# Attention searches packed into shared banks, side copies moved to ScalarE and GpSimd, output projection spread

## The chip, the cores and the metric

The kernel runs on one core of one Trainium2 chip. The metric is device time in microseconds of a whole execution. The kernel before took 1240.12 us (median of three runs, 1236.19 to 1240.14). A profiled execution of it took 1239.26 us; its trace spans 1237.2 us from the first instruction to the last.

## The reference, cut to what matters

The program is a block of three layers over x of 4 sequences, 1024 tokens and 256 channels, all in float32:

```python
x = x + 0.5 * ffn(layernorm(x))     # 8 experts, one per token
x = x + attn(layernorm(x))
x = x + 0.5 * ffn(layernorm(x))

# attn: 16 heads of 16 channels, causal
k, q, v = proj(W_key), proj(W_query), proj(W_value)        # each scaled by 256 ** -0.5
scores = einsum('bhqd,bhkd->bhqk', q, k) * 16 ** -0.5
scores = where(causal, scores, -inf)
out = einsum('bhqk,bhkd->bhqd', softmax(scores), v)
out = einsum('bto,po->btp', heads_joined(out), W_proj) * 256 ** -0.5
```

Only `attn` is touched. A softmax needs each query's largest score before its exponentials.

## The kernel before, in words

The stages follow each other: mixture of experts, projection to q, k and v (`project`), attention (`attend`), mixture again, and the last sum. The attention works in 16 groups: 4 sequences of 4 groups, 4 heads in each. A group has 12 steps (t = 0 to 11), one per tile of 128 keys by up to 512 queries: four for the first half of the queries (512, 384, 256, 128 of them), eight for the second (five of 512, then 384, 256, 128). In a step TensorE makes the transposed scores of two pairs of heads (`s_ps`, line 1548), ScalarE takes their exponentials (1379), GpSimd clears the part above the diagonal in the eight diagonal tiles (1362, steps 0 to 3 and 8 to 11), and one step later TensorE weighs the values with them (`sum_ps`, 1533). ScalarE copies the finished sums of a half (1370, `sums_t`).

q and k are split into three bf16 parts and stand as 96 rows; three more rows of q carry the negative of each query's largest score. So the largest scores of the next group must be known one group ahead. This *search* is side work that runs between the main matmuls. One search takes 128 queries of one head and up to 512 keys: a matmul into a bank (843), a mask of the diagonal block added by a second matmul (847), and a reduction by VectorE (853). A group has 48 of them, 12 per head, with 128, 256, 384 or 512 keys. Behind the last one VectorE splits the maxima into three bf16 parts (`split_top`, 1410 to 1416), TensorE transposes them (`rows`, 1498), and three small DMAs put them into q (`send_rows`, 1322).

Other side work goes through the same three banks (`side`, used in turn): `turn` transposes the sums of a half back (1503), and VectorE divides them (reciprocal 1439, multiplication 1441, into `ao`); `turn_ao` transposes a block of 128 tokens of `ao` (1509, copied by VectorE at 1447); `project` multiplies it with the output weights (1514) and VectorE adds it to x (1451). What stands at which step is worked out by `side_work` (1282): four searches a step, the other half's `turn` at step 2, this half's at step 7, and the eight `turn_ao` and `project` of a sequence at steps 3 to 11 of the first group of the next sequence. In a step the first two items come after the first pair of scores, the third after the second pair, the rest after the weighing. Every bank is handed back on VectorE, by one semaphore `side_used` that counts all uses in order. TensorE, VectorE, ScalarE and GpSimd each work through their instructions in the order in which they are written.

## Time and profile before

| what | value |
|---|---|
| median of three runs | 1240.12 us |
| profiled execution, its span | 1239.26 us, 1237.2 us |
| TensorE (PE) busy, matmuls | 995.4 us (80%), 6549 |
| VectorE (DVE) busy | 886.1 us (72%) |
| ScalarE (ACT) busy | 553.2 us (45%) |
| GpSimd (POOL) busy | 426.7 us (34%) |
| searches' reductions (L853, into `side`) | 720, 359.6 us |

PE is TensorE, PEld its loading of weights, which overlaps the matmuls, DVE VectorE, ACT ScalarE, POOL GpSimd. Busy time is not use: a matmul counts until its results are written, though the next one starts long before. So the starts say more than the durations. A row `x2` stands for two instructions merged. The mean of a stage hides its parts, so stretches are asked for one by one.

### The profile page before, as it was taken

To read this page: it belongs to the slowest core of one execution; us is meant where nothing else is said; L and a number is where in the kernel's file an instruction comes from. 1 tells how busy PE (TensorE), PEld (TensorE's weight loads), DVE (VectorE), ACT (ScalarE), POOL (GpSimd) and SP (SyncE) were. 2 spreads that over 40 slices of the span, in tenths; PEclk is the share of its full clock that TensorE was granted. 3 is DMA by queue.
4 is the path that set the end of the run, shared out by engine and by line. 5 is a ranking of instruction groups with operands and counts; after the bars stand their busy time and mean duration, and the time that the engine had idled before them with its cause. 6 is when DMAs were issued, how large, how long until landed. Compare 5 with 4: busy or idle time off the path is not lost. (4 is left out here: it accounts for less than half of the span.)

```text
span 1237.2 us, 22919 instructions
## 1 busy us (share of the span) xinstructions
PE 995.4 (80%) x6549; PEld 596.4 (48%) x6550; DVE 886.1 (72%) x2171; ACT 553.2 (45%) x913; POOL 426.7 (34%) x682
## 2 busy tenths in 40 slices
PE   4519999927886699999999999999986526999960
PEld 2218787726764234444444444444423315777750
DVE  6775666637898588887888788888824885666644
ACT  3514444315543456654666456654663212444420
POOL 2744655533333122221222112212221653666640
PEclk9659999968998799999999999999998866999995
DMA  8712222232874944441454344440000732222118
GB/s 293 227 32 87 64 64 67 60 110 107 285 248 182 170 76 70 71 70 27 63 71 70 50 68 70 70 70 19 19 2 27 257 124 64 66 62 65 62 49 271
DMA packets 91202, 121.58 MB, mean 98 GB/s; under 512 B 11088, under 2 KB 61296, under 8 KB 90864
## 3 DMA queue, kind: packets, MB, share of 16 engines
q1 hardware_dynamic: 78640, 95.85, 32.7%
q0 software_dynamic: 7488, 20.46, 5.4%
q10 hardware_dynamic: 4992, 4.22, 1.0%
q8 instruction: 46, 0.75, 0.3%
q14 instruction: 36, 0.29, 0.1%
HBM read 76.32 MB, written 43.78 MB: 97 GB/s over the span
## 5 line engine op out<-in xcount | busy, mean ns | idle before, releaser
L853 DVE TENSOR_REDUCE top_scores<-side 128x1 f32<-128x128 f32 x720 | 359.6, 551 | 75.3 <-PE side L847 58.7
L1379 ACT ACTIVATE p_v<-s_ps 128x1024 f32<-128x1024 f32 (+3 forms) x384 | 300.5, 814 | 223.0 <-PE s_ps L1548 220.9
L1362 POOL TENSOR_SCALAR_AFFINE_SELECT p_v<-p_v 128x256 f32<-128x256 f32 x256 | 103.6, 408 | 439.0 <-ACT p_v L1379 438.7
L843 PE MATMUL side<-k,q 96*128 96x128 bf16 x720 | 217.1, 330 | 20.3 <-DVE top_scores L853 8.9
L1548 PE MATMUL s_ps<-q,k 99*128 99x512 bf16 (+3 forms) x768 | 188.7, 329 | 7.0 <-ACT p_v L1379 3.5
L1533 PE MATMUL sum_ps<-p_v,v 128*32 128x512 f32 (+3 forms) x1536 | 165.4, 502 | 1.6 <-POOL p_v L1362 1.5
L843 PEld LDWEIGHTS side<-k,q 96*128 96x128 bf16 x720 | 67.7, 96 | 190.7 <-DVE top_scores L853 145.0
L644 ACT CAST h_high<-h_cols 128x256 fp32r<-128x256 f32 x156 | 63.4, 407 | 155.4 <-DVE h_cols L696 144.8
L696 DVE TENSOR_SCALAR h_cols<-h_cols_ps,b_t 128x128 f32<-128x128 f32 x312 | 88.0, 344 | 61.8 <-PE h_cols_ps L761 61.7
L847 PE MATMUL side<-mask,ident_bf 128*128 128x128 bf16 x480 | 104.7, 221 | 0.0
L597 POOL DMA_INDIRECT x_rows<-xn_tok,x_token x78 | 78.3, 1003 | 63.9 <-POOL x_token L588 56.5
L605 POOL DMA_INDIRECT y_tok<-y_rows,y_token x78 | 77.6, 994 | 64.3 <-POOL y_token L588 63.5
L735 PE MATMUL y_ps<-w,h_high 128*128 x312 | 93.0, 329 | 2.1 <-ACT h_high L644 2.1
L448 POOL TENSOR_TENSOR w_rest<-raw,w 128x512 f32 (+1 forms) x56 | 71.5, 1314 | 62.7 <-DMA raw<-in_L_ffn_W_dram 34.1
L1548 PEld LDWEIGHTS s_ps<-q,k 99*128 99x128 bf16 x768 | 62.0, 99 | 42.8 <-ACT p_v L1379 14.4
L735 PE MATMUL y_ps<-w_rest,h_high 128*128 x312 | 82.2, 282 | 0.0
L676 DVE TENSOR_TENSOR x_rest<-x_cols_ps,x_high 128x256 fp32r<-128x256 f32 x78 | 33.1, 424 | 66.4 <-ACT x_high L631 66.1
L735 PE MATMUL h_ps<-w,x_high 128*128 x156 | 68.2, 437 | 3.3 <-DVE x_rest L676 2.0
L472 PE MATMUL turned<-ident,xn 128*128 128x128 f32 x128 | 29.1, 387 | 47.7 <-DVE xn L317 47.5
L977 POOL TENSOR_TENSOR p_parts<-p_rest,p_parts 128x512 bf16<-128x512 f32 x32 | 38.8, 1226 | 73.8 <-ACT p_parts L998 73.8
L735 PEld LDWEIGHTS y_ps<-w,h_high 128*128 128x128 f32 x312 | 58.3, 187 | 11.1 <-issue 2.7
L735 PE MATMUL h_ps<-w,x_rest 128*128 x156 | 62.5, 401 | 0.0
(190 smaller groups left out, 1675.1 us busy)
## 6 DMA issues: line engine op xcount, KB each, us to landing
raw<-in_L_ffn_W_dram SPq DMA_DIRECT2D x64, 256.0 KB, 3.7
q<-q_parts SPq DMA_DIRECT2D x96, 128.0 KB, 4.6
k<-k_parts SPq DMA_DIRECT2D x96, 128.0 KB, 7.4
xn_tok<-xn SPq DMA_DIRECT2D x16, 512.0 KB, 4.1
v_rows<-p_v SPq DMA_DIRECT2D x16, 512.0 KB, 7.5
v<-v_rows SPq DMA_DIRECT2D x16, 512.0 KB, 9.6
q_parts<-p_parts SPq DMA_DIRECT2D x8, 768.0 KB, 3.6
k_parts<-p_parts SPq DMA_DIRECT2D x8, 768.0 KB, 4.3
```

Of the source, the lines that this page charges most:

```text
L448: nc.gpsimd.tensor_tensor(weight_part(k.w1_rest, k.w2_rest, i * 2 + u, n), raw[slot][:].rearrange("p (c n) -> p c n", c=high.shape[1]), hi ...
L597: nc.gpsimd.indirect_dma_start(out=x_rows[u][:], out_offset=None, in_=k.xn_tok, in_offset=bass.IndirectOffsetOnAxis(ap=x_token[u][:], axis ...
L605: nc.gpsimd.indirect_dma_start(out=k.y_tok, out_offset=bass.IndirectOffsetOnAxis(ap=y_token[u][:], axis=0), in_=y_rows[u][:], in_offset=No ...
L696: last = nc.vector.tensor_scalar(h_cols[u][:, c, :], h_cols_ps[:, c, :], k.b1_t[:, bass.ds(e * KH + c, 1)], 0.0, ALU.add, ALU.max)
L735: last = nc.tensor.matmul(out, left, right.rearrange("p a n -> p (a n)"), start=start and n == 0, stop=stop and n == len(passes) - 1)
L843: last = nc.tensor.matmul(bank[:, 0:keys], q[0:LANES, hd, i * P:(i + 1) * P], kk[0:LANES, hd, h * HALF:h * HALF + keys], start=True, stop= ...
L847: last = nc.tensor.matmul(bank[:, keys - P:keys], k.ident_bf[:], k.mask[:], start=False, stop=True)
L853: return nc.vector.reduce_max(k.top[:, h, hd, i:i + 1], bank[:, 0:keys_sought(i, h)], AX_X)
L1362: nc.gpsimd.affine_select(out=probs[t % 2][:, p, :, 0:P], in_=probs[t % 2][:, p, :, 0:P], compare_op=ALU.is_ge, fill=0.0, base=0, pattern= ...
L1379: nc.scalar.activation(probs[t % 2][:, p, :, 0:n], s_ps[p][:, :, 0:n], ACT.Exp).then_inc(probs_made[p], 1)
L1533: last = nc.tensor.matmul(sum_ps[hd * V_PAD:(hd + 1) * V_PAD, HALF - n:HALF], v[g % 2][:, j, hd, :], probs[t % 2][:, hd // 2, hd % 2, 0:n] ...
L1548: last = nc.tensor.matmul(s_ps[p][:, a, 0:n], kk[g][:, p * 2 + a, j * P:(j + 1) * P], q[g][:, p * 2 + a, first:first + n], start=True, sto ...
```

## The change

Searches with few keys share a bank: four heads with 128 keys, or two with 256, go side by side, with one mask matmul for all and one reduction that gives several results. 48 searches a group become 38. ScalarE copies the row transposes, the turned sums (into `back`) and the transposed output blocks out of their banks, right behind the first exponential of the step or at its end; VectorE takes the reciprocal from `back`, and GpSimd multiplies. Each bank has a semaphore of its own, since two engines hand banks back now. A table `TURN_AO_AT` places the eight output blocks: two at steps 8 and 10 of the sequence's own last group, six at every other step of the next group, each projected one step after its transpose. The projection stage keeps single searches.

```diff
--- before
+++ after
@@ -45,13 +45,30 @@
-AHEAD = 16
-LOOK = (4,) * 12
-LOOK_FIRST = (0, 4) + (6,) * 4 + (7,) * 2 + (6,) * 3 + (4,)
...
-SEARCHES = [(hd, i, h) for hd in range(GROUP) for i in range(SEQ_BLOCKS) for h in range(i // HB + 1)]
+SINGLES = [([(hd, i, h)], min(HALF, (i + 1) * P - h * HALF))
+           for hd in range(GROUP) for i in range(SEQ_BLOCKS) for h in range(i // HB + 1)]
...
+def packed_searches():
+
+    units = []
+    for i in range(SEQ_BLOCKS):
+        for h in range(i // HB + 1):
+            keys = min(HALF, (i + 1) * P - h * HALF)
+            each = HALF // keys
+            units += [([(hd, i, h) for hd in range(first, first + each)], keys) for first in range(0, GROUP, each)]
+    return units
+
+
+SEARCHES = packed_searches()
+NS = len(SEARCHES)
+
+
+AHEAD = 12
+LOOK = (3, 3, 3, 4, 3, 3, 3, 3, 3, 4, 3, 3)
...
-def keys_sought(i, h):
-    return min(HALF, (i + 1) * P - h * HALF)
-
-
-def seek(nc, k, q, kk, bank, n):
-
-    hd, i, h = SEARCHES[n]
-    keys = keys_sought(i, h)
-    last = nc.tensor.matmul(bank[:, 0:keys], q[0:LANES, hd, i * P:(i + 1) * P],
-                            kk[0:LANES, hd, h * HALF:h * HALF + keys], start=True, stop=(i // HB != h))
+def seek(nc, k, q, kk, bank, unit):
+
+    pieces, keys = unit
+    for m, (hd, i, h) in enumerate(pieces):
+        last = nc.tensor.matmul(bank[:, m * keys:(m + 1) * keys], q[0:LANES, hd, i * P:(i + 1) * P],
+                                kk[0:LANES, hd, h * HALF:h * HALF + keys], start=(m == 0), stop=(i // HB != h),
+                                skip_group_check=True)
+    hd, i, h = pieces[0]
     if i // HB == h:
-
-        last = nc.tensor.matmul(bank[:, keys - P:keys], k.ident_bf[:], k.mask[:], start=False, stop=True)
+        out = bank[:, 0:len(pieces) * keys].rearrange("q (m n) -> q m n", n=keys)
+        last = nc.tensor.matmul(out[:, :, keys - P:keys], k.ident_bf[:],
+                                k.mask[:].unsqueeze(1).broadcast_to([P, len(pieces), P]),
+                                start=False, stop=True, skip_group_check=True)
     return last
 
 
-def keep_largest(nc, k, bank, n):
-    hd, i, h = SEARCHES[n]
-    return nc.vector.reduce_max(k.top[:, h, hd, i:i + 1], bank[:, 0:keys_sought(i, h)], AX_X)
+def keep_largest(nc, k, bank, unit):
+
+    pieces, keys = unit
+    hd, i, h = pieces[0]
+    return nc.vector.reduce_max(k.top[:, h, hd:hd + len(pieces), i],
+                                bank[:, 0:len(pieces) * keys].rearrange("q (m n) -> q m n", n=keys), AX_X)
...
+TURN_AO_AT = ((-1, 8), (-1, 10), (0, 0), (0, 2), (0, 4), (0, 6), (0, 8), (0, 10))
...
+def side_steps():
...
+    steps = {}
+    stream = [("search", G, n) for G in range(1, ALL_GROUPS) for n in range(NS)]
+    at, rows = 0, []
+    for G in range(ALL_GROUPS):
+        per = LOOK if G else LOOK_FIRST
+        for t in range(NT):
+            misc = []
+            if t == 2 and G:
+                misc.append(("turn", 2 * G - 1, 0))
+            if t == 7:
+                misc.append(("turn", 2 * G, 0))
+            for j, (back, when) in enumerate(TURN_AO_AT):
+                b, g = divmod(G, GROUPS)
+                if (back, when) == (-1, t) and g == GROUPS - 1:
+                    misc.append(("turn_ao", b, j))
+                if (back, when) == (0, t) and g == 0 and b:
+                    misc.append(("turn_ao", b - 1, j))
+                late = back * NT + when + 1
+                if late < 0 and late + NT == t and g == GROUPS - 1:
+                    misc.append(("project", b, j))
+                if late >= 0 and late == t and g == 0 and b:
+                    misc.append(("project", b - 1, j))
+            some = stream[at:at + per[t]]
+            at += len(some)
+            steps[G, t] = (misc + some[0:1], some[1:2], some[2:] + rows)
+            rows = [("rows", item[1], 0) for item in some if item[2] == NS - 1]
+    tail = [("turn", 2 * ALL_GROUPS - 1, 0)]
+    begun = [j for j, (back, when) in enumerate(TURN_AO_AT) if back < 0]
+    left = [j for j in range(SEQ_BLOCKS) if j not in begun]
+    for n, j in enumerate(left):
+        tail.append(("turn_ao", B - 1, j))
+        if n:
+            tail.append(("project", B - 1, left[n - 1]))
+    tail.append(("project", B - 1, left[-1]))
+    return steps, tail
...
         @block.gpsimd
         def _(pool):
+            def scale_heads(half):
+
+                g, n = half // 2 % GROUPS, half % 2
+                pool.wait_ge(norm_made, half + 1)
+                nc.gpsimd.tensor_tensor(
+                    ao[:, n * HB:(n + 1) * HB, g * GROUP * HEAD:(g + 1) * GROUP * HEAD]
+                    .rearrange("p t (h d) -> p t h d", h=GROUP),
+                    back[:, :, :, 0:HEAD], norm[:].unsqueeze(3).broadcast_to([P, HB, GROUP, HEAD]),
...
+            for G in range(ALL_GROUPS):
+                for t in range(NT):
+                    if t == 3 and G:
+                        scale_heads(2 * G - 1)
+                    if t == 8:
+                        scale_heads(2 * G)
+                    if t in DIAGONAL:
+                        for p in range(2):
+                            pool.wait_ge(probs_made[p], G * NT + (t + 1))
+                            pool.sem_inc(k.passed, 1)
+
+                            nc.gpsimd.affine_select(
+                                out=probs[t % 2][:, p, :, 0:P], in_=probs[t % 2][:, p, :, 0:P], compare_op=ALU.is_ge,
+                                fill=0.0, base=0, pattern=[[0, 2], [1, P]],
+                                channel_multiplier=-1).then_inc(masked[p], 1)
...
         @block.scalar
...
+            def side_result(kind, x, n):
+
+                at = place[kind, x, n]
+                bank = side[at.bank]
+                if kind == "rows":
+                    act.wait_ge(side_made, at.made)
+                    if x:
+                        act.wait_ge(rows_in, 16 * PARTS * x)
+                    nc.scalar.copy(top_rows[:], bank[0:TOP_ROWS, 0:P // 2].bitcast(BF16)).then_inc(side_used[at.bank], 1)
+                elif kind == "turn":
+                    act.wait_ge(side_made, at.made)
+                    if x:
+                        act.wait_ge(ao_made, x)
+                    nc.scalar.copy(back[:], bank[:].rearrange("p (t h d) -> p t h d", t=HB, h=GROUP)
+                                   [:, :, :, 0:HEAD + 1]).then_inc(side_used[at.bank], 1)
+                elif kind == "turn_ao":
+                    act.wait_ge(side_made, at.made)
+                    nc.scalar.copy(ao_t[n % 2][:].rearrange("p c t -> p (c t)"),
+                                   bank[:, 0:KD * P]).then_inc(side_used[at.bank], 1)
...
-
-                    if t == 0 and not fresh:
+                        if p == 0:
+                            for item in steps[G, t][0]:
+                                side_result(*item)
...
         @block.vector
...
-                elif kind == "rows":
-                    if not isinstance(G, int) or G >= 0:
-                        dve.wait_ge(rows_in, 16 * PARTS * (G + 1))
-                    nc.vector.tensor_copy(top_rows[:], bank[0:PARTS * GROUP * SEQ_BLOCKS, 0:P // 2].bitcast(BF16)
-                                          ).then_inc(rows_made, 1)
-                    dve.wait_ge(rows_made, G + 2)
-                    nc.vector.memset(freed[:], 0.0).then_inc(side_used, 1)
-                elif kind == "turn":
-                    halves, of = (G * 2, g) if n == 0 else (G * 2 - 1, (g - 1) % GROUPS)
-                    back = bank[:].rearrange("p (t h d) -> p t h d", t=HB, h=GROUP)
-                    dve.wait_ge(side_used, count.now - 1)
-                    nc.vector.reciprocal(norm[:], back[:, :, :, HEAD]).then_inc(turned_back, 1)
-                    dve.wait_ge(turned_back, halves + 1)
-                    nc.vector.tensor_tensor(
-                        ao[:, n * HB:(n + 1) * HB, of * GROUP * HEAD:(of + 1) * GROUP * HEAD]
-                        .rearrange("p t (h d) -> p t h d", h=GROUP),
-                        back[:, :, :, 0:HEAD], norm[:].unsqueeze(3).broadcast_to([P, HB, GROUP, HEAD]),
-                        ALU.mult).then_inc(side_used, 1)
...
+            def invert(half):
+
+                turned = place["turn", half, 0]
+                dve.wait_ge(side_used[turned.bank], turned.used)
+                if half:
+                    dve.wait_ge(ao_made, half)
+                nc.vector.reciprocal(norm[:], back[:, :, :, HEAD]).then_inc(norm_made, 1)
+
...
+            for G in range(ALL_GROUPS):
+                for t in range(NT):
+                    turned = [item[1] for item in steps[G, t][0] if item[0] == "turn"]
+                    for part in steps[G, t]:
+                        for item in part:
+                            side_result(*item)
+                    for half in turned:
+                        invert(half)
...
         @block.tensor
...
-                    pe.wait_ge(side_used, where["ao"])
+                    pe.wait_ge(ao_made, 2 * GROUPS * (x + 1) - (n < HB))
...
-                        for kind, m in (work[0:2], work[2:3])[p]:
-                            side_product(kind, m, G, b, g, count, where)
+                        for item in steps[G, t][p]:
+                            side_product(*item)
```

The next rows are the order of TensorE. Before, at steps 3 to 5 of the first group of the second sequence (ident,ao is an output transpose, wo_t the projection, side the bank):

```order
L1533 MATMUL sum_ps<-p_v,v0 32x256 x4
L843 MATMUL side1<-k1,q1 128x256
L847 MATMUL side1<-mask,ident_bf 128x128
L1509 MATMUL side2<-ident,ao 128x128 x2
L1548 MATMUL s_ps0<-q0,k0 128x512 x2
L843 MATMUL side0<-k1,q1 128x512
L843 MATMUL side1<-k1,q1 128x384
L847 MATMUL side1<-mask,ident_bf 128x128
L1548 MATMUL s_ps1<-q0,k0 128x512 x2
L843 MATMUL side2<-k1,q1 128x512
L1533 MATMUL sum_ps<-p_v,v0 32x128 x4
```

After, at steps 7 and 8 of the fourth group of the first sequence:

```order
L1576 MATMUL sum_ps<-p_v,v1 32x512 x4
L856 MATMUL side0<-k0,q0 128x512
L862 MATMUL side0<-mask,ident_bf 128x128
L1594 MATMUL s_ps0<-q3,k3 128x512 x2
L1553 MATMUL side1<-ident,ao 128x128 x2
L856 MATMUL side2<-k1,q1 128x128 x4
L862 MATMUL side2<-mask,ident_bf 128x512
L1594 MATMUL s_ps1<-q3,k3 128x512 x2
L856 MATMUL side0<-k1,q1 128x256 x2
L862 MATMUL side0<-mask,ident_bf 128x2x128
L1576 MATMUL sum_ps<-p_v,v1 32x512 x4
```

An output transpose now stands ahead of the searches, between the two pairs of scores, and one step behind the turn of the sums that it reads. The four heads with 128 keys share bank 2.

On VectorE, before, the turn of a half among the reductions (norm is the reciprocal's result):

```order
L853 TENSOR_REDUCE top_scores<-side2 128x1
L853 TENSOR_REDUCE top_scores<-side0 128x1
L853 TENSOR_REDUCE top_scores<-side1 128x1
L1439 RECIPROCAL norm<-side2 128x16
L1441 TENSOR_TENSOR ao<-side2,norm 128x4x64
L853 TENSOR_REDUCE top_scores<-side0 128x1
```

After, at steps 7 and 8 of the same fourth group:

```order
L872 TENSOR_REDUCE top_scores<-side0 128x1
L1479 TENSOR_TENSOR top_scores<-top_scores 128x4x4
L1481 TENSOR_SCALAR top_parts<-top_scores 128x32
L1482 SCALAR_TENSOR_TENSOR a_rest<-top_scores,top_parts 128x32
L1484 CAST top_parts<-a_rest 128x32
L1485 TENSOR_TENSOR top_parts<-a_rest,top_parts 128x32
L1510 RECIPROCAL norm<-a_back 128x16
L872 TENSOR_REDUCE top_scores<-side2 128x4
L872 TENSOR_REDUCE top_scores<-side0 128x2
L872 TENSOR_REDUCE top_scores<-side1 128x2
```

The multiplication has left VectorE; the reciprocal stands behind the step's reductions and the split of the maxima, and the packed reductions have four and two results.

## Rows read from the trace of the kernel before

**Rows 1.** Timeline of ScalarE, starts of groups (start us, us, what; idle before in brackets).
```profile
512.78 1.94 ACT L1379 ACTIVATE p_v<-s_ps 128x1024 f32<-128x1024 f32 x2 [1.72 <-PE s_ps L1548]
...
543.84 1.94 ACT L1379 ACTIVATE p_v<-s_ps 128x1024 f32<-128x1024 f32 x2 [1.72 <-PE s_ps L1548]
...
584.71 1.99 ACT L1379 ACTIVATE p_v<-s_ps 128x1024 f32<-128x1024 f32 x2 [2.38 <-PE s_ps L1548]
```

**Rows 2.** Busy time by stretch (us; PE, PEld, DVE, ACT, POOL busy; clock): three groups.
```profile
402.90:450.20 47.30, 36.67 (x247) 13.78 (x247) 32.49 (x73) 19.46 (x27) 6.52 (x16) 0.86 0.75 119
481.70:512.75 31.05, 30.19 (x235) 12.46 (x234) 26.34 (x60) 19.52 (x26) 6.48 (x16) 1.00 0.45 68
...
915.60:937.90 22.30, 19.50 (x146) 5.79 (x148) 1.36 (x4) 18.95 (x26) 5.79 (x15) 1.00 0.01 1
```

**Rows 3.** Timeline of TensorE in a plain group, steps 7 and 8.
```profile
500.06 1.06 PE L1533 MATMUL sum_ps<-p_v,v 128*32 128x512 f32 x8
501.06 0.61 PE L843 MATMUL side<-k,q 96*128 96x512 bf16 x2
...
501.57 0.59 PE L1548 MATMUL s_ps<-q,k 99*128 99x512 bf16 x2
502.00 0.22 PE L843 MATMUL side<-k,q 96*128 96x128 bf16 x1
502.06 0.22 PE L847 MATMUL side<-mask,ident_bf 128*128 128x128 bf16 x1
...
503.02 0.22 PE L847 MATMUL side<-mask,ident_bf 128*128 128x128 bf16 x1
503.17 1.06 PE L1533 MATMUL sum_ps<-p_v,v 128*32 128x512 f32 x8
504.37 0.39 PE L843 MATMUL side<-k,q 96*128 96x512 bf16 x1
```

**Rows 4.** Waits in the same plain group (us in total, times, longest).
```profile
ACT p_v L1379 <- PE s_ps L1548: 11.4, 12, 1.7
```

**Rows 5.** Timeline of VectorE, end of the searches and the split, same group.
```profile
501.49 1.29 DVE L853 TENSOR_REDUCE top_scores<-side 128x1 f32<-128x512 f32 x2 [0.41 <-PE side L843]
...
503.47 0.42 DVE L1415 CAST top_parts<-a_rest 128x32 bf16<-128x32 f32 x1
503.92 0.19 DVE L1416 TENSOR_TENSOR top_parts<-a_rest,top_parts 128x32 bf16<-128x32 f32 x1
```

**Rows 6.** Groups of VectorE in the same plain group (busy us, mean ns; idle before).
```profile
L853 DVE TENSOR_REDUCE top_scores<-side 128x1 f32<-128x512 f32 x25 | 16.8, 686 | 2.9 <-PE side L847 2.0 <-PE side L843 0.6
...
L853 DVE TENSOR_REDUCE top_scores<-side 128x1 f32<-128x128 f32 x8 | 2.2, 281 | 0.0
L1441 DVE TENSOR_TENSOR ao<-side,norm 128x256 f32<-128x256 f32 x2 | 0.8, 424 | 0.1
```

**Rows 7.** Groups of ScalarE by form: a copy of 256 columns from PSUM.
```profile
L631 ACT CAST x_high<-x_cols_ps 128x256 fp32r<-128x256 f32 x78 | 29.3, 376 | 60.2 <-PE x_cols_ps L744 59.9
```

**Rows 8.** Groups of GpSimd by form: two inputs, 512 columns.
```profile
L448 POOL TENSOR_TENSOR w_rest<-raw,w 128x512 f32 x48 | 61.1, 1311 | 60.7 <-DMA raw<-in_L_ffn_W_dram 32.0 <-ACT w L249 28.6
```

**Rows 9.** Timeline of TensorE in a group with the output projection.
```profile
563.01 0.39 PE L1509 MATMUL side<-ident,ao 128*128 128x128 f32 x2
...
564.10 0.38 PE L1548 MATMUL s_ps<-q,k 99*128 99x512 bf16 x1
```

**Rows 10.** Timeline of TensorE, the row transpose of the 15th group.
```profile
907.13 0.23 PE L1498 MATMUL side<-ident_bf,top_parts 128*96 128x128 bf16 x1 [2.10 <-DVE top_parts L1416]
```

**Rows 11.** Busy time and granted clock right behind it (columns as in rows 2).
```profile
907.41:910.82 3.41, 3.41 (x14) 0.63 (x12) 0.27 (x2) 1.10 (x2) 0.41 (x1) 0.50 0.04 7
```

**Rows 12.** Timeline of the tail.
```profile
939.16 0.59 ACT L1370 COPY sums_t<-sum_ps 128x512 f32<-128x512 f32 x1 [1.28 <-PE sum_ps L1533]
...
941.42 0.98 PE L1509 MATMUL side<-ident,ao 128*128 128x128 f32 x4 [0.90 <-DVE ao L1441]
...
952.35 0.42 DVE L1451 SCALAR_TENSOR_TENSOR x<-side,x 128x256 f32<-128x256 f32 x1 [0.53 <-PE side L1514]
```

More of the change, by code:

```diff
@@ L1513, in side_product @@
+                    pe.wait_ge(side_used[turned.bank], turned.used)
                     for c in range(KD):
@@ L1536, in weigh @@
                 last.then_inc(sum_made, 1)
-            def group(G, b, g, count, where, look=2, left=True, post=False):
-                for t, (h, j) in enumerate(tiles):
+            side_product("rows", 0, 0)
+            for G in range(ALL_GROUPS):
+                for t, (h, j) in enumerate(TILES):
                     first, n = span(t)
-                    work = side_work(t, look, left, post)
                     if t == 0:
                         pe.wait_ge(rows_in, 16 * PARTS * (G + 1))
+                        if G == 1:
+                            pe.wait_ge(ones_set, 2)
+                            pe.wait_ge(pool_ones_set, 1)
```

299 lines of the change are left out of this document (120 added, 179 removed).

## The prediction

> **What bounds the kernel now.** I read the slices of the page first, then the starts of the groups, busy time by stretch, and last the order of starts on TensorE and VectorE inside one group. The change touches only the attention stage, 402.9 to 952.8 us [rows 2, 12] of a span of 1237.2 us. Its first exponential of a group recurs after 31.06 us (512.78 to 543.84), and after 40.87 us in the group that also carries the output projection of the sequence before (543.84 to 584.71) [rows 1]. Of the 16 groups, seven are plain (second and third of each sequence, less the 15th), three are a sequence's fourth, three carry a projection, and the first, 15th and 16th are special.
>
> In a plain group TensorE is busy 30.19 of 31.05 us, VectorE 26.34, ScalarE 19.52, GpSimd 6.48 [rows 2]. A busy TensorE includes the tail of each matmul, so I count starts instead. Two score matmuls of 512 columns take 0.43 us from start to next start, a 128-column search 0.06, a mask 0.06, the eight weighing matmuls of a 512 tile 1.00, and the change from a search or mask to weighing 0.1 more than the columns [rows 3]. A group has 36 x 512 columns of scores and as many of searches (2 x 36 x 0.215 = 15.5), 32 masks (1.9), tiles worth nine of 512 (9.0, and I add 0.4 for the fixed part of short ones), twelve such changes (1.2), and eight transposes with the row transpose (1.0): 29.0 us. So TensorE needs 29.0 and spends 2.05 waiting. ScalarE waits 11.4 us of the group for scores, that is, for TensorE [rows 4]; it has room. VectorE's reductions of 512 keys find it idle 2.9 us, put down to TensorE [rows 6]: neither of the two is the bound throughout, and three banks let them drift apart little. An example: the weighing that starts at 503.17 is followed only 1.20 us later, not 1.00, by a search [rows 3], while VectorE was busy until 504.1 with the split of the maxima [rows 5].
>
> **The change part by part.** *Packed searches.* 48 searches become 38, 32 masks become 22, with the same columns. One reduction of 512 costs 686 ns, of 128 costs 281 [rows 6], and two in a row of 512 take 1.29 us [rows 5], so 0.60 from start to start; hence 0.065 us plus 0.135 per 128 columns. Before: 24 of 512, 8 each of 384, 256, 128: 24 x 0.60 + 8 x (0.47 + 0.33 + 0.20) = 22.4. After: 30 of 512 and 8 of 384: 21.8. On TensorE ten masks fewer save about 0.01 each. Several results per reduction are not in these rows; at worst each segment costs a fixed part again, which gives back the 0.6.
>
> *Copies and scaling.* VectorE loses two multiplications a group (424 ns [rows 6]), the row copy with its memset, and eight copies a sequence; the reciprocals stay. With the packing it falls by 2.0 us (0.6, twice 0.42, 0.3, and 0.24 of a cast, below) to about 24 of 29. ScalarE gains three copies a group and eight a sequence; a 128x256 copy of it took 376 ns [rows 7], so 1.1 us a group, on an engine with 11 us idle. That cover exists everywhere but in the 16th group.
>
> *GpSimd's multiplication.* A two-input operation 128x512 took 1311 ns there [rows 8], so 128x256 lies between 0.42 (VectorE's own) and 1.31; I take 0.75, half of the row and a fixed part. Behind it on GpSimd stand the two masks of a tile. At step 8 I count from the end of step 7: last search reduced 0.9, split 1.0 (1.2 in the rows, where its cast met a GpSimd mask and took 0.42 [rows 5]; GpSimd now stands still there), reciprocal 0.25, multiplication 0.75, two masks 0.9, semaphores 0.3: 4.1. TensorE wants those masks for weighing after 3.2 of step 8 and 1.1 of step 9: 4.3. At step 3 the same sum without the split is 3.0, against 2.1 of that step and 1.3 of step 4. No stall, with margins of 0.2 and 0.4 us. The Trainium skill ("GPSIMD Engine Reference", Engine selection) says that two-input elementwise work is about twice as slow there as on VectorE; by that an estimate is 0.85 us instead of 0.75, and the sum would be 0.3 us worse. No row has this operation.
>
> *Waits that go.* Per step VectorE now has 3 x 0.60 = 1.8 us against TensorE's mean 2.4, and a bank comes round once a step. Step by step one place is left where it is late: step 3 has four searches and the reciprocal before them (2.6 us against 1.7), which holds the fourth search 0.4 us. I take a plain group as 29.4; the ends are 29.0 and 31.05. Seven x 1.65 = -11.6.
>
> *Output projection.* One block costs TensorE 1.09 us (563.01 to 564.10) [rows 9]. Two of the eight blocks now stand in the sequence's fourth group at steps 8 and 10, six in the next group at steps 0 to 11. The six: 29.4 + 6 x 1.09 = 35.9 for 40.87, three times: -14.9. The two bring a new wait. The first output transpose of step 8 needs the multiplication of the half that was transposed back one step earlier; by the count above that is done at 2.95 after step 7, and TensorE, in order, has come there at 0.43 with the first scores issued. Behind it stand all of step 8, so it idles 2.6 us (2.2 to 3.2 for 0.42 to 1.31). The only idle time like that in this stage's trace at full clock, 2.10 us before 907.13 [rows 10], was followed by 3.41 us at a granted clock of 0.50, the 1.2 GHz level [rows 11]; 1.7 us would be lost. I take it each time (0 is the other end). Fourth group: 29.4 + 2 x 1.09 + 2.6 + 1.7 = 35.9, +4.8, three times +14.5.
>
> *First, 15th, 16th group and tail.* In the first, VectorE is busy 32.49 us [rows 2], nearly all of it after the k and q loads; its searches fall from 64 to 51, some 2 us of it: -1.5. The 15th has two thirds of the searches: -1.0. The 16th has none, and ScalarE is busy 18.95 of 22.3 us [rows 2]: two turn copies, two output copies (1.1), and half a microsecond for a shorter form of the wait at step 8: +2.0 (0 to 3). The tail, 939.16 to 952.77 [rows 12], does six blocks, not eight (2.2 us), and its first two transposes now run during the chain copy, reciprocal, multiplication, which leaves TensorE idle 0.90 us ahead of the first of them now [rows 12]: 2.2, those 0.9, and 1.5 for the copies beside TensorE's work: -4.6 (2 to 5.5).
>
> Sum: -11.6 - 14.9 + 14.5 - 1.5 - 1.0 + 2.0 - 4.6 = -17.1 us. The profiled execution took 1239.26 us (1237.2 of span and 2.1 around it), 0.9 under the median 1240.12; so 1222.2, and 1223 as a median.
>
> **Rivals.** *The waits stay.* If the 2.05 us come from three banks used in turn and not from VectorE's load, plain, first and 15th groups gain nothing: -17.1 + 14.1 = -3. In the six groups with output blocks VectorE catches up during TensorE's extra work, so half would stay there: 6 x 0.8 = +5. Together +2, so 1242. For it: VectorE is idle 4.7 us of a group already [rows 2]. Against it: the late search of rows 3 comes just while VectorE splits the maxima [rows 3, 5].
>
> *Slower: GpSimd's multiplication holds the masks.* Its operand is a [4, 4, 16] pattern with a repeated factor, and no GpSimd row has that. By the margins above, a price p over 0.95 us delays the weighing of step 9, over 1.15 that of step 4, in 15 groups, and the three waits at step 8 grow besides. 15 x (2p - 2.1) + 3 x (p - 0.75) = 17.1 at p = 1.54: from there on it is slower. At 2.0 us it costs 32: 1255. Against it: 1.31 is the price of twice the columns.
>
> *The clock stays up.* If it does and the fourth search of step 3 finds its bank free, 3 x 1.7 and 14 x 0.4 more come back: 1212. For it: one row is thin evidence for the clock.
>
> **How the numbers follow.** Forecast 0.58, waits stay 0.15, slower 0.10, faster still 0.17. A change under 0.3% (3.7 us) can't be told from none here. The forecast lies wholly beyond that but for 0.01, which goes to "same" with the first rival: faster 0.74, same 0.16, slower 0.10. The range 1211 to 1243 leaves out the slower case and the low half of the last.
>
> **What would show it.** Plain groups 29 to 30 us apart; fourth groups near 36, with an idle of 2 to 3 us on TensorE before the output transpose of step 8 put down to GpSimd, and a half clock behind it; groups with a projection near 36; reductions of 686 ns whatever number of results; multiplications under 1 us; a tail of about 9 us. It is wrong if plain groups stay at 31, if weighing waits for masks in every group, or if the step-8 wait is missing.

## The result and the profile after

The changed kernel took 1217.61 us (median of four runs, 1215.42 to 1220.1) beside 1238.63 for the kernel before: a ratio of 0.9833, 95% interval 0.9805 to 0.9861. The forecast was 1223, against 1240. In the profiled executions the span fell from 1237.2 to 1216.6 us, of which attention is 18.0.

The starts of the groups on ScalarE, answering [rows 1] (start, duration, what; idle before in brackets):

```profile
510.83 1.94 ACT L1453 ACTIVATE p_v<-s_ps 128x1024 f32<-128x1024 f32 x2 [1.50 <-PE s_ps L1594]
545.01 1.02 ACT L1453 ACTIVATE p_v<-s_ps 128x1024 f32<-128x1024 f32 x1 [1.22 <-PE s_ps L1594]
581.24 1.94 ACT L1453 ACTIVATE p_v<-s_ps 128x1024 f32<-128x1024 f32 x2 [1.22 <-PE s_ps L1594]
610.53 1.94 ACT L1453 ACTIVATE p_v<-s_ps 128x1024 f32<-128x1024 f32 x2 [1.22 <-PE s_ps L1594]
639.82 1.94 ACT L1453 ACTIVATE p_v<-s_ps 128x1024 f32<-128x1024 f32 x2 [1.22 <-PE s_ps L1594]
677.16 1.02 ACT L1453 ACTIVATE p_v<-s_ps 128x1024 f32<-128x1024 f32 x1 [1.22 <-PE s_ps L1594]
```

A plain group recurs after 29.29 us (581.24 to 610.53, 610.53 to 639.82) where it took 31.05; one with the projection after 36.23 (545.01 to 581.24) where it took 40.87; a sequence's fourth now takes 34.18 (510.83 to 545.01) or 37.34 (639.82 to 677.16). Busy time of the first group, a plain one, and the 16th, with the columns of [rows 2]:

```profile
403.30:451.95 48.65, 38.02 (x240) 14.58 (x241) 31.32 (x57) 19.77 (x28) 7.03 (x17) 0.80 0.81 114
581.20:610.50 29.30, 29.30 (x225) 12.17 (x224) 24.18 (x46) 19.85 (x29) 7.50 (x18) 1.00 0.51 74
...
900.90:925.00 24.10, 21.83 (x162) 7.72 (x160) 1.36 (x4) 20.23 (x30) 7.21 (x17) 1.00 0.00 1
```

In the plain group TensorE is busy all of its 29.30 us, and VectorE 24.18, down from 26.34. ScalarE's wait for scores went from 11.4 us [rows 4] to 8.6. The costliest VectorE groups of that stretch and GpSimd's multiplication over the whole kernel (busy us, mean ns; idle before), beside [rows 6, 8]:

```profile
L872 DVE TENSOR_REDUCE top_scores<-side 128x1 f32<-128x512 f32 x25 | 16.3, 685 | 3.5 <-PE side L862 2.0 <-PE side L856 1.3
...
L872 DVE TENSOR_REDUCE top_scores<-side 128x4 f32<-128x512 f32 x2 | 1.3, 662 | 0.2 <-PE side L862 0.2
L1386 POOL TENSOR_TENSOR ao<-a_back,norm 128x256 f32<-128x256 f32 x32 | 19.8, 620 | 225.7 <-DVE norm L1510 225.7
```

Four results in a reduction cost what one does, 662 and 685 ns, and GpSimd's multiplication 620. The new wait at step 8 of a fourth group, on the timeline of three engines:

```profile
531.59 0.19 DVE L1485 TENSOR_TENSOR top_parts<-a_rest,top_parts 128x32 bf16<-128x32 f32 x1
531.70 0.25 DVE L1510 RECIPROCAL norm<-a_back 128x16 f32<-128x16 f32 x1
532.03 0.62 POOL L1386 TENSOR_TENSOR ao<-a_back,norm 128x256 f32<-128x256 f32 x1 [12.22 <-DVE norm L1510]
532.80 0.41 PE L1553 MATMUL side<-ident,ao 128*128 128x128 f32 x2 [2.40 <-POOL ao L1386]
```

TensorE idles 2.40 us ahead of the first output transpose: the transpose waits for GpSimd's multiplication, that for the reciprocal, and that stands behind the end of the split of the maxima. The two later fourth groups show the same 2.40. Right behind the three of them the granted clock was (third number from the end of a row):

```profile
530.00:536.80 6.80, 4.40 (x32) 2.43 (x31) 3.85 (x10) 3.16 (x5) 1.38 (x3) 1.00 0.00 1
661.60:668.40 6.80, 6.57 (x27) 3.21 (x28) 2.08 (x3) 1.75 (x4) 0.85 (x3) 0.50 0.00 0
...
794.70:798.10 3.40, 3.40 (x17) 0.90 (x14) 1.39 (x2) 1.35 (x2) 0.41 (x1) 0.50 0.03 5
```

It stayed at 1.00 after the first, and was at 0.50, the 1.2 GHz level, for 6.8 us after the second and 3.4 after the third. That alone makes groups with the same work 34.18, 37.34 and 35.80 us. The row transpose of the 15th group, which stood 2.10 us idle in [rows 10], now has no idle before it, and the tail of [rows 12] is 8.97 us long, from the copy at 926.19 to the end of the last addition at 934.73 + 0.43 = 935.16:

```profile
894.73 0.23 PE L1543 MATMUL side<-ident_bf,top_parts 128*96 128x128 bf16 x1
...
926.19 0.58 ACT L1420 COPY sums_t<-sum_ps 128x512 f32<-128x512 f32 x1 [1.20 <-PE sum_ps L1576]
...
934.73 0.43 DVE L1501 SCALAR_TENSOR_TENSOR x<-side,x 128x256 f32<-128x256 f32 x1 [0.44 <-PE side L1558]
```

### The profile page after: what moved, and what is told of

Its sections match the earlier page's. It is cut to its first block and busy times, and to the rows that moved or that the text cites. A ratio compares the mean times of both kernels' runs of the same rounds, so it can differ in the third digit from the quotient of the medians.

```text
span 1216.6 us, 22545 instructions
## 1 busy us (share of the span) xinstructions
PE 985.6 (81%) x6399; PEld 592.4 (49%) x6400; DVE 844.5 (69%) x1925; ACT 571.7 (47%) x993; POOL 444.1 (37%) x714
## 5 line engine op out<-in xcount | busy, mean ns | idle before, releaser
L872 DVE TENSOR_REDUCE top_scores<-side 128x1 f32<-128x512 f32 (+3 forms) x570 | 350.5, 656 | 101.8 <-PE side L862 76.1
L856 PE MATMUL side<-k,q 96*128 96x512 bf16 (+2 forms) x720 | 210.7, 334 | 9.3 <-DMA k<-k_parts 8.1
L856 PEld LDWEIGHTS side<-k,q 96*128 96x128 bf16 x720 | 63.5, 98 | 163.6 <-issue 100.9
L1386 POOL TENSOR_TENSOR ao<-a_back,norm 128x256 f32<-128x256 f32 x32 | 19.8, 620 | 225.7 <-DVE norm L1510 225.7
L1594 PEld LDWEIGHTS s_ps<-q,k 99*128 99x128 bf16 x768 | 66.8, 99 | 62.8 <-ACT p_v L1453 17.3
L862 PE MATMUL side<-mask,ident_bf 128*128 128x128 bf16 (+2 forms) x330 | 82.4, 250 | 0.0
```

The source lines that it names most:

```text
L856: last = nc.tensor.matmul(bank[:, m * keys:(m + 1) * keys], q[0:LANES, hd, i * P:(i + 1) * P], kk[0:LANES, hd, h * HALF:h * HALF + keys], ...
L862: last = nc.tensor.matmul(out[:, :, keys - P:keys], k.ident_bf[:], k.mask[:].unsqueeze(1).broadcast_to([P, len(pieces), P]), start=False, ...
L872: return nc.vector.reduce_max(k.top[:, h, hd:hd + len(pieces), i], bank[:, 0:len(pieces) * keys].rearrange("q (m n) -> q m n", n=keys), AX_X)
L1594: last = nc.tensor.matmul(s_ps[p][:, a, 0:n], kk[G % GROUPS][:, p * 2 + a, j * P:(j + 1) * P], q[G % GROUPS][:, p * 2 + a, first:first + n ...
```

## The experiments

Each kernel was timed beside the kernel before (1236.5 to 1238.6 us as a median; the 1240.12 of the first row is from the three runs ahead of the prediction). Group lengths are those of its profile: its shortest plain group, the fourth groups, one with the projection.

| run | median us | ratio to before (95%) | plain | fourth | projection |
|---|---|---|---|---|---|
| before | 1240.12 | | 31.05 | 31.05 | 40.88 |
| after | 1217.61 | 0.9833 (0.9805-0.9861) | 29.29 | 34.2-37.3 | 36.23 |
| packed only | 1209.76 | 0.9775 (0.9756-0.9795) | 29.18 | 29.18 | 39.55 |
| all but packing | 1239.07 | 1.0010 (0.9998-1.0021) | 30.82 | 37.3 | 37.20 |
| output transpose one step later | 1205.43 | 0.9736 (0.9720-0.9752) | 29.29 | 31.8 | 36.23 |
| scaling on VectorE | 1224.51 | 0.9900 (0.9877-0.9922) | 30.34 | 34.5-36.2 | 36.79 |
| blocks in one group | 1205.29 | 0.9746 (0.9724-0.9768) | 29.29 | 29.3 | 38.33 |
| scaling twice | 1216.73 | 0.9840 (0.9812-0.9867) | 29.29 | 34.8 | 36.22 |
| single, even load | 1239.77 | 1.0022 (1.0005-1.0039) | 30.98 | 36.8 | 37.63 |
| scaling from the bank | 1202.23 | 0.9725 (0.9702-0.9749) | 29.25 | 31.6 | 36.51 |
| single, by step length | 1242.01 | 1.0032 (1.0020-1.0044) | 31.05 | 35.4-37.0 | 38.60 |
| packed, in short steps | 1210.93 | 0.9786 (0.9763-0.9809) | 29.83 | 32.4 | 36.42 |
| best | 1200.12 | 0.9694 (0.9674-0.9715) | 29.25 | 29.26 | 38.20 |
| after, again | 1216.07 | 0.9834 (0.9810-0.9859) | 29.29 | 34.2-35.7 | 36.23 |

**Packing alone, and all but packing.** The first takes the kernel before and only the new list of searches with its table of three or four a step (in a step one search, not two, then comes after the first pair of scores). The second takes the changed kernel, keeps those places, and goes back to single searches (its diff):

```diff
-SEARCHES = packed_searches()
+SEARCHES = SINGLES
-LOOK = (3, 3, 3, 4, 3, 3, 3, 3, 3, 4, 3, 3)
+LOOK = (4,) * 12
-LOOK_FIRST = (0, 3) + (5,) * 4 + (5,) * 2 + (5,) * 3 + (3,)
+LOOK_FIRST = (0, 4) + (6,) * 4 + (7,) * 2 + (6,) * 3 + (4,)
```

> The kernel before with the packed searches alone (38 searches, 22 masks, the table of three or four per step); copies and multiplications stay on VectorE, the output projection stays in eight steps of one group, banks are counted together as before. Theory of the prediction (TensorE waits because VectorE is loaded): packing is worth 0.6 of the 2.0 us that VectorE was to lose, so a plain group comes to about 30.4 us from 31.05 and the whole to about 1229 us. Rival, the number of searches per step counts and not VectorE's load (four searches on two or three banks in turn against three): a plain group comes to about 29.4 by this alone and the whole to about 1216. Rival, the packing does nothing by itself: 31.0 and 1238.

> The changed kernel with 48 single searches, four a step, as before; all its other parts stay. Theory of the prediction: VectorE has lost 1.4 of 2.0 us, so a plain group comes to 30.0 against 29.29, and the whole to about 1217.6 + 14 x 0.7 = 1227. Rival, the packing makes nearly all the gain in the plain groups: they go back to about 31, and the whole to about 1241. Rival, the packing counts for nothing once copies and multiplications have left VectorE: 29.3 and 1217.

Packing alone gives more than the whole change, and all the rest without it gives nothing in total (its groups with a projection are 3.7 us shorter, its fourth groups 6.2 us longer). Both whole times are nearest to the rivals' 1216 and 1241, not to the 1229 and 1227 of the prediction's theory. Busy time of a plain group, of packing alone and, in the next fence, of all but packing:

```profile
609.14:638.32 29.18, 29.18 (x225) 12.17 (x224) 25.18 (x50) 19.18 (x26) 6.41 (x16) 1.00 0.45 74
```

```profile
621.73:652.55 30.82, 30.40 (x235) 12.66 (x234) 24.75 (x56) 19.75 (x30) 7.50 (x18) 1.00 0.49 70
```

VectorE has less to do in the second (24.75 against 25.18 us), and the group is 1.64 us longer. VectorE's total load is therefore not what makes TensorE wait, and the theory behind the -11.6 of the prediction falls. What differs is the searches, 48 on three banks against 38. The place where it bites in the kernel before, VectorE and TensorE around the split (step 8 of a plain group):

```profile
637.11 0.17 DVE L1410 TENSOR_TENSOR top_scores<-top_scores 128x16 f32<-128x16 f32 x1
...
638.32 1.68 DVE L853 TENSOR_REDUCE top_scores<-side 128x1 f32<-128x128 f32 x4
638.66 0.39 PE L843 MATMUL side<-k,q 96*128 96x512 bf16 x1
...
639.46 0.39 PE L843 MATMUL side<-k,q 96*128 96x512 bf16 x1
...
640.06 0.23 PE L843 MATMUL side<-k,q 96*128 96x128 bf16 x1 [0.21 <-DVE top_scores L853]
```

and in packing alone, the same place:

```profile
658.17 0.17 DVE L1428 TENSOR_TENSOR top_scores<-top_scores 128x16 f32<-128x16 f32 x1
...
659.14 2.06 DVE L870 TENSOR_REDUCE top_scores<-side 128x4 f32<-128x512 f32 x3
659.97 0.39 PE L854 MATMUL side<-k,q 96*128 96x256 bf16 x2
...
660.70 0.33 PE L854 MATMUL side<-k,q 96*128 96x384 bf16 x1
```

For 1.2 us (637.11 to 638.32) VectorE reduces nothing. With four searches a step TensorE has used up its three banks within the step, comes to the next while VectorE works off those it missed, and waits: the search at 640.06 starts 0.60 us after the one at 639.46, where 0.22 is usual. With three a step each bank comes round once a step, and a break of about 1 us (658.17 to 659.14; the cast takes 0.18 there and not 0.42) stays inside that. The split explains a part only: against packing alone, step by step, 0.8 us of the waits of the kernel before stand at steps 8 and 9, behind this break, and 0.6 at step 3 and 0.45 at step 11, the tiles of 128 queries, where TensorE has the least other work between its searches. That three banks are the limit is read from these rows; no run has another number of banks. A rule of the Trainium skill ("Perfetto Trace Analysis", Optimization Strategy) reads the same gap in every repetition, on the engine that should be full, as a possible sign of too few buffers in PSUM; the waits of the kernel before, 1.8 us in each plain group by the gaps between TensorE's starts and at the same steps, agree, and fewer turns of the same three banks ended them.

**Is it the number, the evenness, or the place?** Three tables of searches, all else as it was:

```diff
 # single, even load: each step two of 512 keys and (384, 128) or (256, 256)
-SEARCHES = SINGLES
+SEARCHES = [unit for m, (a, b) in enumerate(FILL) for unit in (LONG[2 * m], a, LONG[2 * m + 1], b)]
 # single, by step length: the run above with
-LOOK = (4,) * 12
+LOOK = (4, 5, 3, 2, 4, 5, 5, 5, 4, 5, 4, 2)
 # packed, in short steps: the changed kernel with
-LOOK = (3, 3, 3, 4, 3, 3, 3, 3, 3, 4, 3, 3)
+LOOK = (3, 2, 4, 4, 4, 3, 2, 2, 3, 3, 4, 4)
```

> The run with single searches (48, four a step), with nothing but their order changed: every step has two of 512 keys and either 384 and 128 or 256 and 256, so VectorE's reductions of a step come to 1.87 us in each; in the order before they are 1.6, 1.73 and 2.27 us in turn. Theory A, the even load of packed steps ends TensorE's waits: plain groups fall from 30.8-31.1 to about 29.4, the whole from 1239 to about 1219. Theory B, it is the number of searches a step (four on three banks against three): plain groups stay at 30.8 to 31, the whole at 1236 to 1240.

> The run with 48 single searches of even load, with another table alone: 4, 5, 3, 2, 4, 5, 5, 5, 4, 5, 4, 2 searches in the twelve steps instead of four in each, so that a step in which TensorE has little other work (the steps on tiles of 256 and 128 columns) carries fewer. In the run with four a step TensorE's waits stand in just those steps (up to 0.39 us each, 1.6 us of a group together). Theory A, a wait arises where a step's searches come faster than VectorE can answer three banks, whatever the whole group's load: plain groups fall from 31.0-31.3 to 29.4-29.8, the whole from 1239 to about 1220. Theory B, 48 bank turns are too many wherever they stand: the waits move into the long steps, plain groups stay within 30.7 to 31.3, the whole at 1236 to 1242.

> The changed kernel with another table of packed searches alone: 3, 2, 4, 4, 4, 3, 2, 2, 3, 3, 4, 4 in the twelve steps instead of 3 or 4 evenly, so that steps with little other work carry four and long ones two; 38 in all, as before. Theory A (searches come faster than VectorE answers in short steps): waits come back there, plain groups 30.2 to 31, the whole 1230 to 1240. Theory B (the number in the group counts): plain groups 29.3 to 29.6, the whole near 1218.

Neither even load nor a table that fits the steps helps 48 searches: 30.98 and 31.05 us, with VectorE at 24.86 and 24.92. The waits only move: counted as above, the table by step length takes step 3 from 0.41 us to nothing, but step 8, a long one, rises from 0.52 to 0.89 and step 2 from 0.18 to 0.38. Packed searches with four in the short steps give 29.83, between the two theories' ranges: waits do come back there (0.38 us at step 3, 0.3 at steps 10 and 11), but this placement costs 0.54 us, and the step from 48 to 38 is worth 1.7. How the 1.7 divides between fewer turns and the absence of reductions under 384 keys was not separated, as packing does both at once.

That last kernel showed something else, and its 1210.93 us lie below both theories for it. Its fourth groups are 32.4 us, so the idle at step 8 is all but gone although only the table was changed:

```profile
656.72 0.24 DVE L1510 RECIPROCAL norm<-a_back 128x16 f32<-128x16 f32 x1
657.04 0.62 POOL L1386 TENSOR_TENSOR ao<-a_back,norm 128x256 f32<-128x256 f32 x1 [9.74 <-DVE norm L1510]
657.81 0.41 PE L1553 MATMUL side<-ident,ao 128*128 128x128 f32 x2 [0.20 <-POOL ao L1386]
...
659.26 0.17 DVE L1479 TENSOR_TENSOR top_scores<-top_scores 128x16 f32<-128x16 f32 x1
```

Here the 38th search falls into step 8 instead of step 7, so the split (659.26) comes behind the reciprocal (656.72) and not ahead of it. One search more or less ahead decided 2.2 us of idle.

**Output blocks: the wait at step 8, and the spread.** One step later, and the spread undone:

```diff
 # output transpose one step later
-TURN_AO_AT = ((-1, 8), (-1, 10), (0, 0), (0, 2), (0, 4), (0, 6), (0, 8), (0, 10))
+TURN_AO_AT = ((-1, 9), (-1, 10), (0, 0), (0, 2), (0, 4), (0, 6), (0, 8), (0, 10))
 # blocks in one group
+TURN_AO_AT = ((0, 3), (0, 4), (0, 5), (0, 6), (0, 7), (0, 8), (0, 9), (0, 10))
```

> The changed kernel with the first output transpose of a sequence at step 9 of its fourth group instead of step 8; nothing else moves. Theory: GpSimd's multiplication ends about 2.8 us after step 7, TensorE comes to the transpose at about the same time, so the idle of 2.40 us goes in three groups and with it the half clock (0, 3.2 and 1.6 us): 3 x 2.4 + 4.8 = 12 us less, about 1206 us, fourth groups about 31.5. Rival, the idle only moves, to another wait of the same step or to the masks of step 9: 1214 to 1218. Rival, the clock falls for another reason than the idle and still does so: fourth groups 31.5 plus up to 3.4 us, about 1210.

> The changed kernel with all eight output blocks of a sequence in the next group, at its steps 3 to 10, as before the change; packing, copies on ScalarE and multiplications on GpSimd stay. Theory: the spread as placed costs more than it gives. Fourth groups fall to 29.3 us (-4.9, -8.1, -6.5 = -19.5), groups with a projection rise by two blocks of 1.16 to 38.6 (+7), the 16th falls by 1.9, the tail does eight blocks again (+2.5): -12, about 1206 us. Rival, blocks in steps next to each other are dearer (1.30 us each, as in the run with packing alone, 39.55 us a group): +10 for the three groups instead of +7, about 1209. Rival, the spread pays as the prediction's sum has it for the six blocks (-14.9 of a group of 40.87): the three groups come back to about 40.9 and the whole to 1213 or more.

Both came within a microsecond of the theory's time. One step later a fourth group is 31.85 us at full clock (first fence). With all blocks in one group the fourth is a plain one and the group behind it 38.33 (second fence):

```profile
635.35:667.20 31.85, 31.66 (x238) 14.19 (x237) 25.42 (x48) 20.74 (x32) 7.55 (x18) 1.00 0.43 67
```

```profile
635.44:664.73 29.29, 29.29 (x225) 12.16 (x224) 24.23 (x46) 19.85 (x29) 7.53 (x18) 1.00 0.47 74
664.73:703.06 38.33, 38.21 (x273) 19.98 (x272) 28.44 (x54) 23.53 (x38) 7.62 (x18) 1.00 0.39 57
```

So the spread gains nothing by itself: 31.8 + 36.2 = 68.0 us a pair without the wait, 67.6 unspread, and as placed it costs some 12 us of the 1217.6 (11 by the ratios to the kernel before). A block in steps of its own cost 1.16 us of a group ((36.23 - 29.29)/6), in adjoining steps 1.13 ((38.33 - 29.29)/8). The rest of the change shows in the projection groups: 38.33 against 39.55 us with packing alone. It is not the scaling on GpSimd, since the best version below has it on VectorE and takes 38.20; that leaves the copies on ScalarE and the separate semaphores of the banks, which no run parts.

**Scaling: where and how long.** On VectorE behind the reciprocals; on GpSimd twice; on VectorE straight from the bank, ahead of the step's searches (the diffs are shortened):

```diff
 # scaling on VectorE
-                nc.gpsimd.tensor_tensor(
+                nc.vector.tensor_tensor(      # called at the end of invert(half)
 # scaling twice
+                nc.gpsimd.tensor_tensor(spare[:] ..., back[:, :, :, 0:HEAD], norm[:] ..., ALU.mult)
 # scaling from the bank: in VectorE's side_result, no copy to back
+                elif kind == "turn":
+                    nc.vector.reciprocal(norm[:], turned[:, :, :, HEAD]).then_inc(norm_made, 1)
+                    nc.vector.tensor_tensor(ao[...], turned[:, :, :, 0:HEAD], norm[:] ..., ALU.mult).then_inc(ao_made, 1)
```

> The changed kernel with the two multiplications of a group on VectorE, behind the reciprocals, and none on GpSimd. Theory, TensorE now bounds a plain group (29.19 of 29.29 us is counted from its starts) and VectorE has room: plain groups 29.3 to 29.7, the idle at step 8 about 2.2 us instead of 2.4, the whole within 1215 to 1224. Rival, taking the multiplications off VectorE is what ended TensorE's waits: 0.85 us of the 1.75 come back in each of 14 groups, plain groups near 30.1 and the whole near 1229.

> The changed kernel with each of GpSimd's multiplications done twice in a row, the first into a spare tile: 1.24 us instead of 0.62. By the prediction's margins (weighing of step 9 late from 0.95 us, that of step 4 from 1.15): 15 x (2 x 1.24 - 2.1) = 5.7, and 3 x 0.62 = 1.9 at step 8, together +7.6, about 1225 us, plain groups near 29.7. Rival, the margins are wider by 0.2 us or more, since VectorE's splits and reciprocals end earlier than was counted: only the three waits at step 8 grow, +2, about 1219.5, plain groups at 29.3 to 29.6 as they are.

> The changed kernel with reciprocal and multiplication on VectorE, both reading the transposed sums in their bank, ahead of the searches of the step, and no copy of them on ScalarE; packing and the spread output blocks stay. Theory: with the multiplications on VectorE behind ScalarE's copy plain groups were 30.33, since VectorE's searches stood behind that copy; read from the bank there is nothing to wait for, so plain groups come to 29.2 to 29.3 though VectorE is as busy. The multiplication is done before step 8, so the idle of 2.4 us and the clock's falls go too: fourth groups about 31.6, the 16th about 23.4, the whole 1202 to 1206 us. Rival, VectorE's load itself is what counts: plain groups 30.3, the whole about 1217.

Scaling on VectorE came out near the rival, at 30.34 us for its 30.1 (the whole, 1224.5, lies between theory and rival); but the last run has VectorE as busy (25.17 us of a plain group against 25.21) and 29.25 us. So again it is not the load. At step 3 of the slower one (VectorE and TensorE):

```profile
590.23 0.24 DVE L1505 RECIPROCAL norm<-a_back 128x16 f32<-128x16 f32 x1
590.51 0.52 DVE L1493 TENSOR_TENSOR ao<-a_back,norm 128x256 f32<-128x256 f32 x1
590.95 1.87 DVE L872 TENSOR_REDUCE top_scores<-side 128x1 f32<-128x512 f32 x3
591.68 0.39 PE L856 MATMUL side<-k,q 96*128 96x512 bf16 x1 [0.54 <-DVE top_scores L872]
```

Reciprocal and multiplication stand at the head of the step with four searches, and TensorE waits 0.54 us for a bank; at step 8 they stand right behind the split, a break of 1.6 us (603.41 to 605.01), and two waits of some 0.2 us follow. My expectation had put this down to ScalarE's copy, and that was wrong: at step 3 the copy had ended at 588.13, two microseconds earlier. From the bank the same work makes a break of 0.87 us, no shorter than the 0.72 above, but it stands in step 2, with three searches, and apart from the split:

```profile
609.60 0.26 DVE L1481 RECIPROCAL norm<-side 128x16 f32<-128x16 f32 x1
609.89 0.42 DVE L1484 TENSOR_TENSOR ao<-side,norm 128x256 f32<-128x256 f32 x1
610.47 4.74 DVE L872 TENSOR_REDUCE top_scores<-side 128x1 f32<-128x512 f32 x8
```

So as far as these two runs show, what counts is where VectorE's break between two reductions falls, and at step 8 how long it is. From the bank the transpose at step 8 has no idle, since the multiplication is done in step 7, and GpSimd is not in the chain.

The multiplication twice changed the idle, and one group more:

```profile
659.90 0.62 POOL L1387 TENSOR_TENSOR spare<-a_back,norm 128x256 f32<-128x256 f32 x1 [11.64 <-DVE norm L1514]
660.48 0.62 POOL L1390 TENSOR_TENSOR ao<-a_back,norm 128x256 f32<-128x256 f32 x1
661.25 0.41 PE L1557 MATMUL side<-ident,ao 128*128 128x128 f32 x2 [2.98 <-POOL ao L1390]
```

2.98 for 2.40 us, and plain groups at 29.29. In the first 14 groups no weighing waited for masks at a price of 1.24 us. In the 15th it did, behind the multiplication of step 8, as it had at 0.62 us; first the changed kernel, then the multiplication twice:

```profile
896.31 1.06 PE L1576 MATMUL sum_ps<-p_v,v 128*32 128x512 f32 x8 [0.53 <-POOL p_v L1405]
```

```profile
892.14 1.06 PE L1580 MATMUL sum_ps<-p_v,v 128*32 128x512 f32 x8 [1.10 <-POOL p_v L1409]
```

That group, in which TensorE has searches only as far as step 8, took 27.88 us for 27.30. The whole, 1216.73, was still not above the changed kernel's 1217.61, since the clock did not fall behind the longer idles.

**The clock, and the best version.**

> The changed kernel once more. The fourth groups were 34.2, 37.3 and 35.8 us, with the same idle of 2.40 us at step 8 and clock stretches at 0.50 of 0, 6.8 and 3.4 us behind it. If the clock's answer to that idle is a matter of when it falls, these three differ again and in another order, and the first group (48.6 us) comes out up to 3 us shorter with the clock's rise; the whole 1212 to 1220. If each place has its own cause, the same three values come back.

> Reciprocal and multiplication on VectorE from the bank (the run at 1202 us), with the output blocks of the first three sequences in steps 3 to 10 of the next group, and of the last sequence three in its own group (steps 8, 9, 10) and five in the tail. By the groups of earlier runs: a sequence's fourth group and the next together 67.55 instead of 68.12 (-1.7 for three), the last group +0.5, a block less in the tail -1.1: about 1200 us. Rival, with VectorE at the multiplications the eight blocks in a row cost more (39.55 + 29.18 = 68.7 as with packing alone): 1203 or more.

The changed kernel again had the same three idles of 2.40 us and fourth groups of 34.18, 35.74 and 34.18. Its first group, and the clock behind the second and the third idle:

```profile
404.30:450.10 45.80, 35.80 (x239) 13.77 (x240) 30.84 (x57) 19.67 (x28) 7.03 (x17) 0.86 0.82 121
...
659.85:663.26 3.41, 3.22 (x16) 1.81 (x20) 0.86 (x2) 1.19 (x2) 0.41 (x2) 0.50 0.00 0
...
790.80:797.60 6.80, 6.80 (x52) 3.67 (x52) 3.81 (x7) 3.28 (x5) 1.44 (x4) 1.00 0.03 7
```

The same three values did not come back: behind the second idle the clock fell both times, for 6.8 and 3.4 us, behind the third once, behind the first in neither. So the place does not settle what the clock does; what does settle it these runs don't show.

The best version scales from the bank, keeps the first three sequences' blocks in steps 3 to 10 of the next group, and puts three blocks of the last sequence in its own last group:

```diff
-TURN_AO_AT = ((-1, 8), (-1, 10), (0, 0), (0, 2), (0, 4), (0, 6), (0, 8), (0, 10))
+IN_NEXT = tuple((0, when) for when in range(3, 11))
+TURN_AO_AT = (IN_NEXT,) * (B - 1) + (((-1, 8), (-1, 9), (-1, 10)) + IN_NEXT[3:],)
```

A fourth group and the next come to 29.26 + 38.20 = 67.5 us, as expected. At 1200.12 us it is 38 us below the kernel before and 17 below the changed one; from the run at 1202.23 the intervals do not separate it.

## Why the prediction came out as it did

The time was 4 to 5 us lower than forecast, well within the range. Step by step, in the profiled executions:

| term | predicted | measured |
|---|---|---|
| seven plain groups | -11.6 | -13.07 |
| three with projection | -14.9 | -13.95 |
| three fourth groups | +14.5 | +14.17 |
| first group | -1.5 | +1.42 |
| 15th | -1.0 | -3.72 |
| 16th | +2.0 | +1.78 |
| tail | -4.6 | -4.64 |
| outside attention | 0 | -2.6 |

Inside attention that is -18.0 for -17.1. So near a total is in part luck: 2.9 us too much in the first group and 2.7 too little in the 15th cancel.

- *What bounds the kernel.* TensorE's need of 29.0 us, counted from starts, was right: 29.18 is reached where it never waits. That the remaining 2.05 us came from VectorE's load was wrong, and it is the step of the prediction that failed; that its number nearly held is luck. It gave packing 0.6 of VectorE's 2.0 us; packing alone shortened the group by 1.87 us, more than the whole change (1.76), and the relief of copies and scaling without it by 0.23 at most. The prediction had even written that with three searches "a bank comes round once a step", but counted it as a matter of VectorE's time.
- *The rival "waits stay"* had the mechanism, three banks used in turn, and the wrong conclusion: it took the banks as unchanged, while packing cuts 48 turns to 38. The reading that spoke against it, that the late search falls while VectorE splits, was a true row read for the wrong thing: it showed a break, not a load.
- *Residual wait.* 0.4 us at step 3 was expected; TensorE's excess over its starts there is 0.1. Hence 29.29 and not 29.4, 0.2 of the 1.5 us that the seven groups gave beyond the forecast; the other 1.3 come from the second groups of a sequence, which started from 31.31 or 31.57 and not 31.05 and came to 29.29 too.
- *GpSimd's multiplication* was 0.62 us, not 0.75. The margins (late from 0.95 and 1.15 us) were too narrow for 14 groups, where nothing was late at 1.24 and the formula gave +5.7 for 15, and too wide for the 15th, whose weighing waited 0.53 us already at 0.62. (By its own terms the sum at step 3 is 3.1, not 3.0, and that margin 0.3, not 0.4.) The slower rival, from 1.54, stays untested beyond 1.24. The rule of the Trainium skill that two-input work there takes about twice VectorE's time ("GPSIMD Engine Reference", Engine selection) would make it 0.85 as an estimate; the trace has 620 against 424 ns [rows 6], 1.46 times.
- *The wait at step 8* was predicted at 2.6 us and is 2.40, at the place and with the chain named. The half clock behind it was taken as 1.7 us each time; it cost 0, 3.2 and 1.6, a mean of 1.6, and in the run again 0, 1.6 and 0. The sum met by the luck of a mean, and "the clock stays up" was half right.
- *Projection groups* are 36.23, not 35.9: a block costs 1.16, not 1.09.
- *First group.* The sign was missed. VectorE's part did fall (32.49 to 31.32 us), but the clock's mean there was 0.80 instead of 0.86 [rows 2]. In the run again it was 0.86, and the group 45.82 us, 1.4 below before: as far as one execution each shows, the term of -1.5 was right for equal clocks.
- *15th.* Mis-sized: the wait of 2.10 us and the 3.41 us at half clock of [rows 10, 11] went, and were not in the sum.
- *Outside attention* the span lost 2.6 us, where no computation was changed: 0.4 more ahead of attention, 2.9 less behind it. The stretch behind attention takes 278.5 to 283.4 us in the profiles of the other kernels, in which it is the same, 284.4 before and 281.5 after; so the difference is no larger than this spread, and no effect of the change is shown.

## What to carry to other kernels

Before a wait is put down to a loaded engine, compare runs by that engine's busy share: here a VectorE busy 24.75 of 30.82 us kept TensorE waiting and one busy 25.18 of 29.18 did not. Count instead how many buffers' worth of work the producer issues per repetition and how long the consumer's longest break is; fewer, larger units can be worth more than moving work to idle engines. And where a product goes through three engines in order, look at what stands ahead of each link: a step's delay of the consumer, or one search less ahead of it, removed all or all but 0.20 us of an idle of 2.40.

## What the runs showed of the hardware

- The same idle of TensorE, 2.40 us at full clock, was followed by a granted clock of 0.50 for 6.8, 3.4 and 3.4 us in three of six cases and not at all in three; after idles of 2.98 us (scaling twice) it stayed at 1.00 in all three, and after idles of 2.72 us (all but packing) it fell in all three, for 3.4 us each. Over all 21 idles of 2.15 to 2.98 us ahead of this transpose, in seven profiles, it fell behind 13, and the length of the idle does not order them.
- A reduction of 512 elements took 685 ns for one result, 686 for two and 662 for four.
- VectorE's cast in the split took 0.42 us in the 11 splits of the kernel before in which a GpSimd mask ran beside it (as the mask from 503.44 beside the cast at 503.47, [rows 5]), and 0.18 in the five without; in the changed kernel it took 0.18 in 15 splits without a mask and 0.32 in the one with. A multiplication of VectorE took 0.52 us at 590.51 in the run with scaling on VectorE, where GpSimd's masks ran from 590.35 to 591.30, and 0.42 at 604.67, where the mask ended at 604.78.
